# Down-projection sums by accumulating DMAs, and h made by GpSimd, in an attention and gated-FFN kernel

**Profile.** The page is one execution under the profiler, slowest core; times in us unless marked ns, Lnnn a source line. Parts: engine busy times, 40 slices in busy tenths (PEclk is TensorE's granted clock), DMA queues, the critical chain, the costliest instruction groups (busy, mean ns, idle before and its releaser), DMA issues.

```text
span 113.9 us, 2741 instructions; the slowest of 8 cores (112.7 to 113.9 us)
## 1 busy us (share of the span) xinstructions
PE 96.4 (85%) x954; PEld 80.4 (71%) x954; DVE 90.7 (80%) x228; ACT 79.9 (70%) x164; POOL 63.8 (56%) x76
## 2 busy tenths in 40 slices
PE   6960699697899999999999999999999999986500
PEld 6950588595569769858987999998876877764300
DVE  0006999999798957649877897999799899999991
ACT  3000447687536838975899999987999898969840
POOL 4003659999936904405344000066199999998781
PEclk9999557999999999999999999999999999999995
DMA  1899999999999999999500000000000000000014
GB/s 29 192 274 270 307 375 212 212 238 219 188 161 176 160 173 188 181 179 161 117 10 0 6 0 0 0 3 6 0 0 0 6 0 3 0 0 0 9 34 150
DMA packets 6286, 12.07 MB, mean 106 GB/s; under 512 B 256, under 2 KB 2944, under 8 KB 6144
## 3 DMA queue, kind: packets, MB, share of 16 engines
q0 software_dynamic: 2224, 5.51, 30.0%
q1 hardware_dynamic: 3088, 5.24, 16.0%
q10 hardware_dynamic: 960, 1.14, 4.1%
HBM read 16.87 MB, written 0.52 MB: 153 GB/s over the span
## 4 chain that ended last, share of the span: by engine, by line
PE 50%; DVE 24%; DMA 9%; issue 8%; ACT 6%; DVEq 0%; ACTq 0%
PE bank L1133 20%; DMA wqkv<-wqkv 9%; PE bank L1068 7%; PE bank L1041 7%; DVE bn L708 5%; PE bank L1229 5%; PE bank L1205 4%; PE bank L1005 4%; DVE xnT L733 3%; DVE u L774 3%; DVE ysum L774 3%; ACT y_part L540 2%; DVE absmax L814 2%; DVE g L774 1%; PE bank L1086 1%
## 5 line engine op out<-in xcount | busy, mean ns | idle before, releaser
L1133 PE MATMUL bank<-xnT,gate_up 128*128 128x256 f16 x224 | 30.4, 272 | 1.0 <-DVE u L774 0.6
L1133 PEld LDWEIGHTS bank<-xnT,gate_up 128*128 128x128 f16 x224 | 20.8, 97 | 5.9 <-DVE u L774 2.3
L774 DVE SCALAR_TENSOR_TENSOR g<-bank,gate_dq,g 128x256 f32<-128x256 f32 x37 | 17.7, 478 | 6.0 <-PE bank L1133 5.1
L398 POOL TENSOR_TENSOR ysum<-ysum,y_part 128x1024 f32<-128x1024 f32 (+1 forms) x10 | 20.3, 2030 | 0.9
L774 DVE SCALAR_TENSOR_TENSOR u<-bank,up_dq,u 128x256 f32<-128x256 f32 x37 | 17.5, 474 | 0.0
L1133 PE MATMUL bank<-h,down 128*128 128x256 f16 x112 | 16.0, 272 | 1.6 <-DVE ysum L774 0.7
L708 DVE BATCH_NORM_STATS2 bn<-x_rows 128x6 f32<-128x512 f32 x16 | 10.0, 676 | 8.4 <-DMA x_rows<-x 8.4
L404 POOL TENSOR_TENSOR h<-h 128x512 f16<-128x512 f32 x6 | 6.9, 1156 | 16.7 <-ACT h L561 16.7
L540 ACT ACTIVATE y_part<-bank,down_dq 128x256 f32<-128x256 f32 x34 | 14.1, 482 | 2.0 <-PE bank L1133 2.0
L1005 PE MATMUL bank<-ident,x_rows 128*128 128x128 f32 x64 | 10.0, 303 | 5.7 <-POOL x_rows L339 4.9
L1041 PE MATMUL bank<-xnT,wqkv 128*128 128x256 f16 (+1 forms) x72 | 12.7, 326 | 1.5 <-POOL wqkv L354 1.0
(11 more groups left out here) (123 smaller groups left out, 183.2 us busy)
## 6 DMA issues: line engine op xcount, KB each, us to landing
x_rows<-x SPq DMA_DIRECT2D x3, 1024.0 KB, 18.3
gate_up<-gate_up_q POOLq DMA_DIRECT2D x1, 2560.0 KB, 31.9
down<-down_q POOLq DMA_DIRECT2D x1, 1792.0 KB, 33.1
x_rows<-x SPq DMA_DIRECT2D x2, 512.0 KB, 9.3
gate_up<-gate_up_q POOLq DMA_DIRECT2D x1, 1024.0 KB, 19.8
wqkv<-wqkv ACTq DMA_DIRECT2D x1, 768.0 KB, 10.3
x_res<-xT SPq DMA_DIRECT2D x1, 512.0 KB, 27.0
wo<-wo SPq DMA_DIRECT2D x1, 256.0 KB, 21.1
```

Of the source, the lines that this page charges most:

```text
L398: nc.gpsimd.tensor_tensor(ysum[:, js[0]:], ysum[:, js[0]:], y_part[:, tile % Y_RING, js[0]:], ALU.add).then_inc(s["y_added"], 1)
L774: nc.vector.scalar_tensor_tensor(dst, ffn_out(item), scale, dst, ALU.mult, ALU.add).then_inc(s["dve_drained"], 1)
L1133: last = nc.tensor.matmul(ffn_out(item), w, moving, start=(part == 0), stop=(part == 1))
```

**Starting point.**

| quantity | value |
| --- | --- |
| device time, median of 3 runs | 115.63 us (115.60 to 115.64) |
| span of the profiled execution, slowest core | 113.9 us (cores 112.7 to 113.9) |
| busy over the span: TensorE, VectorE, ScalarE, GpSimd | 96.4, 90.7, 79.9, 63.8 us |
| busy in 88 to 96 us: TensorE, VectorE, ScalarE, GpSimd | 7.46, 7.25, 7.22, 7.86 us |
| busy in 100 to 104 us, the same | 3.18, 3.73, 2.90, 3.86 us |
| busy in 104 to 108 us, the same | 2.50, 4.00, 3.44, 3.34 us |
| share of the 16 DMA engines in 72 to 104 us | 0.00 to 0.01 |
| chain that ended last, by engine | TensorE 50%, VectorE 24%, DMA 9%, issue 8%, ScalarE 6% |

**Computes.**

```python
def attn(x, Wqkv, bqkv, Wo, bo):                # x: 1 x 2048 x 512, d = 128
    q, k, v = split(x @ Wqkv + bqkv)
    p = softmax(q @ k.T / sqrt(128))
    return (p @ v) @ Wo + bo

def ffn(x, gate, up, down):                     # int4 weights, scale by group of 128 inputs
    W = lambda q, s: (q.reshape(O, In // 128, 128) * s[:, :, None]).reshape(O, In)
    h = silu(x @ W(gate).T) * (x @ W(up).T)     # 512 -> 1792
    return h @ W(down).T                        # 1792 -> 512

xn = layernorm(x)
out = x + attn(xn) * silu(ffn(xn))
```

**Patch.** Down tiles 0, 1, 3 and 5 are summed in `early_sum`, tiles 2, 4 and 6 in `other_sum`. Tile 0 (ScalarE and VectorE), tile 1 (VectorE) and tile 2 (ScalarE) are written or added there by the engines; tiles 3 to 6 are drained to `y_part` and added by DMAs from SBUF to SBUF that accumulate, issued by GpSimd; a fifth such DMA adds `other_sum` to `early_sum`. Tile 7 starts `ysum`. Of tiles 8 to 11 VectorE adds j 0 and 1, GpSimd j 2 and 3; before, this held from tile 9. `early_sum` is added to `ysum` near the end, half by VectorE and half by GpSimd. For pairs 0 to 5 GpSimd makes the product h, its f16 hi part and the lo part, and silu is written to one of two SBUF buffers (before: SBUF for pair 0, a PSUM bank for the others). Pair 6 stays as it was, with semaphores of its own and VectorE's part placed two items later.

```diff
-POOL_Y = 8
+LATE_Y = 7
+JOINED_BY_DMA = {3: "early", 4: "other", 5: "early", 6: "other"}
...
-        return scaled_by_vector(item) or tile == 1 or tile >= OT - 2 or (tile > POOL_Y and at < 2)
+        return scaled_by_vector(item) or tile == 1 or tile >= OT - 2 or (tile > LATE_Y and at < 2)
...
-    return tile - FIRST_ADDED + 1
+    return tile - LATE_Y
+
+
+def joins(tile):
+
+    return 16 * sum(1 for t, into in JOINED_BY_DMA.items() if t <= tile and into == JOINED_BY_DMA[tile])
...
+        early_sum = sb("early_sum", [P, HT, OWN], F32)
+        other_sum = sb("other_sum", [P, HT, OWN], F32)
...
-        silu32 = sb("silu32", [P, 2, OWN], F32)
+        silu32 = sb("silu32", [P, 2, 2, OWN], F32)
...
-            return silu_ps.rearrange("p (b r) -> p b r", r=OWN) if u else silu32[:]
+            return silu32[:, u % 2] if u < PAIRS - 1 else silu_ps.rearrange("p (b r) -> p b r", r=OWN)
+
+        def y_of(tile):
+
+            if tile in (0, 1):
+                return early_sum
+            if tile == 2:
+                return other_sum
...
+            def join_y(tile):
+                into, landed = ((early_sum, "early_joined") if JOINED_BY_DMA[tile] == "early" else
+                                (other_sum, "other_joined"))
+                pool.wait_ge(*drained(("y", tile, HT - 1)))
+                if tile == 3:
+                    pool.wait_ge(*drained(("y", 1, HT - 1)))
+                elif tile > 4:
+                    pool.wait_ge(s[landed], joins(tile - 2))
+                pool.dma_start(into[:], y_part[:, tile % Y_RING], accum_op=ALU.add).then_inc(s[landed], 16)
+
+            def join_sums():
+
+                pool.wait_ge(s["early_joined"], joins(5))
+                pool.wait_ge(s["other_joined"], joins(6))
+                pool.dma_start(early_sum[:], other_sum[:], accum_op=ALU.add).then_inc(s["sums_joined"], 16)
+
             def add_y(tile):
-                js = [j for j in range(HT) if not drained_by_vector(("y", tile, j))]
-                pool.wait_ge(*drained(("y", tile, js[-1])))
-                if tile == FIRST_ADDED:
-                    pool.wait_ge(*drained(("y", tile - 1, HT - 1)))
+                pool.wait_ge(*drained(("y", tile, HT - 1)))
+                if tile == LATE_Y + 1:
+                    pool.wait_ge(*drained(("y", LATE_Y, HT - 1)))
                 else:
                     pool.wait_ge(s["y_added"], y_adds(tile - 1))
-                nc.gpsimd.tensor_tensor(ysum[:, js[0]:], ysum[:, js[0]:],
-                                        y_part[:, tile % Y_RING, js[0]:], ALU.add
+                nc.gpsimd.tensor_tensor(ysum[:, 2:], ysum[:, 2:], y_part[:, tile % Y_RING, 2:], ALU.add
                                         ).then_inc(s["y_added"], 1)
 
-            def h_lo(u):
+            def add_early_sum():
+
+                pool.wait_ge(s["sums_joined"], 16)
+                pool.wait_ge(s["y_added"], y_adds(OT - 3))
+                nc.gpsimd.tensor_tensor(ysum[:, 2:], ysum[:, 2:], early_sum[:, 2:], ALU.add
+                                        ).then_inc(s["y_added"], 1)
+
+            def make_h(u):
+                pool.wait_ge(s["silu_done"], u + 1)
+                for tile in (2 * u, 2 * u + 1):
+                    if tile in POOL_ADDS:
+                        pool.wait_ge(s["gu_added"], both_added(tile))
+                    else:
+                        pool.wait_ge(*drained(("u", tile, HT - 1)))
+                if u >= 2:
+                    pool.wait_ge(s["h_lo_ready"], u - 1)
+                nc.gpsimd.tensor_tensor(h32[:, u % 2], silu_of(u), u32[:, u % G_RING], ALU.mult
+                                        ).then_inc(s["h_ready"], 1)
+                if u >= H_RING:
+                    pool.wait_ge(*produced(("y", 2 * (u - H_RING) + 1, HT - 1)))
+                pool.wait_ge(s["h_ready"], u + 1)
+                nc.gpsimd.tensor_copy(h16[:, u % H_RING, 0], h32[:, u % 2]).then_inc(s["h_hi_ready"], 1)
                 pool.wait_ge(s["h_hi_ready"], u + 1)
                 nc.gpsimd.tensor_tensor(h16[:, u % H_RING, 1], h32[:, u % 2], h16[:, u % H_RING, 0],
...
-            for kp in range(KP):
-
-                if kp == 2:
-                    h_lo(0)
-
-
+            make_h(0)
             for u in range(MAIN, len(FFN_STEPS)):
                 if u < PAIRS:
-                    h_lo(u - 1)
+                    make_h(u - 1)
                 if u == MAIN:
                     add_gate_up(FIRST_Y)
                     add_gate_up(FIRST_Y + 1)
+                if u == PAIRS - 1:
+                    join_sums()
                 for tile in (2 * u - 4, 2 * u - 3):
-                    if u > MAIN and not drained_by_vector(("y", tile, HT - 1)):
+                    if tile in JOINED_BY_DMA:
+                        join_y(tile)
+                    if LATE_Y < tile < OT - 2:
                         add_y(tile)
+            add_early_sum()
...
-                    if tile - Y_RING >= FIRST_ADDED:
-                        act.wait_ge(s["y_added"], y_adds(tile - Y_RING))
+                    if tile - Y_RING in JOINED_BY_DMA:
+                        act.wait_ge(*joined(tile - Y_RING))
                     if tile in POOL_ADDS:
                         act.wait_ge(s["gu_added"], both_added(tile))
-                    dst = y_part[:, tile % Y_RING, at, :] if tile else ysum[:, at, :]
+                    dst = y_of(tile)[:, at, :] if tile in (0, 2, LATE_Y) else y_part[:, tile % Y_RING, at, :]
                     scale = down_dq[:, at, tile:tile + 1]
...
-            def h_hi(u):
-                act.wait_ge(s["h_ready"], u + 1)
-                if u >= H_RING:
-                    act.wait_ge(*produced(("y", 2 * (u - H_RING) + 1, HT - 1)))
-                nc.scalar.activation(h16[:, u % H_RING, 0], h32[:, u % 2], ACT.Copy
-                                     ).then_inc(s["h_hi_ready"], 1)
...
-                    dst = ysum[:, at, :]
-                    if tile == 1 or drained_by_vector(("y", tile - 1, at)):
+                    dst = y_of(tile)[:, at, :]
+                    if at >= 2 and tile == OT - 2:
+                        dve.wait_ge(s["y_added"], y_adds(OT - 2))
+                    else:
                         dve.wait_ge(*drained(("y", tile - 1, at)))
-                    else:
-                        dve.wait_ge(s["y_added"], y_adds(tile - 1))
...
-                nc.vector.tensor_tensor(h32[:, u % 2], silu_of(u), u32[:, u % G_RING], ALU.mult
-                                        ).then_inc(s["h_ready"], 1)
...
+                    if u == u_last + 1 and n == 2:
+                        dve.wait_ge(s["sums_joined"], 16)
+                        dve.wait_ge(*drained(("y", OT - 4, 1)))
+                        nc.vector.tensor_tensor(ysum[:, 0:2], ysum[:, 0:2], early_sum[:, 0:2], ALU.add
+                                                ).then_inc(s["early_added"], 1)
+                        dve.wait_ge(s["early_added"], 1)
                     if u == u_last + 1 and n == 2:
                         last_h_lo(1)
```

More of the change, by code:

```diff
@@ L135, in added_by_pool @@
     return kind != "y" and tile in POOL_ADDS and at == HT - 1
-FIRST_ADDED = 2
 def y_adds(tile):
-    return tile - FIRST_ADDED + 1
+    return tile - LATE_Y
+def joins(tile):
+    return 16 * sum(1 for t, into in JOINED_BY_DMA.items() if t <= tile and into == JOINED_BY_DMA[tile])
 def both_added(tile):
@@ L247, in build @@
             sum_inverted o_scaled o_transposed o_hi_ready o_lo_ready
-            attn_product attn_stored last_h_lo_ready dve_small ffn_product dve_drained act_drained
+            attn_product attn_stored early_joined other_joined sums_joined early_added last_h_ready last_h_hi_ready last_h_lo_ready dve_small ffn_product dve_drained act_drained
             gu_added silu_done h_ready h_hi_ready h_lo_ready y_added final_silu final_scaled
@@ L271, in silu_of, with joined @@
         def silu_of(u):
-            return silu_ps.rearrange("p (b r) -> p b r", r=OWN) if u else silu32[:]
+            return silu32[:, u % 2] if u < PAIRS - 1 else silu_ps.rearrange("p (b r) -> p b r", r=OWN)
[4 more added lines that the diff above has]
+                return other_sum
+            return ysum
+        def joined(tile):
+            return s["early_joined" if JOINED_BY_DMA[tile] == "early" else "other_joined"], joins(tile)
         def last_silu_at(j):
@@ L550, in silu @@
                     act.wait_ge(*drained(("g", 2 * u + 1, HT - 1)))
[L551 to L554, removed]
+                if u >= 2:
+                    act.wait_ge(s["h_ready"], u - 1)
                 nc.scalar.activation(silu_of(u), g32[:, u % G_RING], ACT.Silu).then_inc(s["silu_done"], 1)
-            def h_hi(u):
-                act.wait_ge(s["h_ready"], u + 1)
-                if u >= H_RING:
-                    act.wait_ge(*produced(("y", 2 * (u - H_RING) + 1, HT - 1)))
-                nc.scalar.activation(h16[:, u % H_RING, 0], h32[:, u % 2], ACT.Copy
```

(26 more changed lines are left out.)

**Estimate beforehand.** The prediction took GpSimd to pace the middle steps before the change and TensorE after it; 1.6 + 0.5 - 0.8 = 1.3 us off gave 114.3 us, with 8 chances in 10 for 113.2 to 115.7 us.

**Effect.** The kernel now needs 0.94% more time.

The changed kernel took 116.83 us (median of 4 runs, 116.35 to 117.02) where the kernel before took 115.63 us. The ratio is 1.0094 with a 95% interval of 1.0073 to 1.0114: slower by about 1.1 us. In some runs the cores of one die show a lower granted clock and the kernel takes some 11 us longer; such runs, one of 126.67 us of the kernel before among them, are in no median or ratio here. The profiled execution took 116.35 us, with a span of 114.5 us on its slowest core, core 5.

What follows compares the result with a forecast made beforehand.

Steps and rivals of the forecast that it cites:

- The tail was priced at 0.8 us: VectorE's tail: two more drains, 0.4 us each, plus 0.68 us side sum, less 0.68 us for h: 0.8 us later.
- the two delays: Tail: VectorE 0.8 us later, GpSimd ending near 108.8 instead of 107.62 us; overlapping, so 0.8 us charged once.
- GpSimd sets the pace: Middle steps: GpSimd goes round with no idle time, one step lasting about 5.95 us; the other engines have a little slack.
- Steps of 5.4 us paced by TensorE: Middle steps after the change: TensorE paces at 5.4 us, 0.55 us less in each of three steps, 1.6 us.
- 0.5 us from step 2 and the start of the softmax: Step 2 and softmax start, relieved of the same two operations, give perhaps 0.5 us together.
- GpSimd's own prices: GpSimd's new work: product at most 1.27 us, copy 1.16 us, 3.6 us per pair; DMA issues 1 us each.
- The rival that was given: Accumulating DMA issues hold GpSimd 1.5 us or more, steps stay 5.95 us, longer tail remains: 116.4 us; slower given 0.20.

**Why the prediction was wrong.**

The prediction said 114.3 us, in a range of 113.2 to 115.7 us; measured were 116.83 us, 1.0094 times the kernel before. The main cause of the loss is the way back into `ysum` of the sum kept aside, here the side sum: a last DMA, then an addition on VectorE and one on GpSimd. With these three left out, and all else of the change kept, the kernel took 114.66 us, 0.9903 times the kernel before.

- **The tail was priced at 0.8 us; this step failed.** It counted work alone: two drains more and 0.68 us for the side sum on VectorE, less its share of h. The first and the last of these were right: from the silu of pair 5 to VectorE's first lo part of h of the last pair it took 0.1 us more, where 0.8 less 0.68 us had been forecast. The side sum was mis-sized. From that lo part to the second, the kernel before needed 2.40 us, the change 3.6 us on six cores and 4.4 us on two; with 0.16 us more behind it, for which no cause was found, the tail costs 1.5 us on the six cores and 2.2 us on the two others, and the slowest core sets the time. The addition took 0.94 to 0.97 us instead of 0.68 us, as it ran into a GpSimd addition and ended 0.55 us after it, and it stood behind a wait of 0.3 us, on the two cores 1.05 to 1.12 us, for a DMA. This DMA was the step that the sum lacked altogether: it takes 4.5 us from issue to landing and can be issued only when GpSimd is through with h of pair 5 and the DMA of tile 6 has landed. On the slowest core that one took 5.3 us, and the two DMAs stand in the chain that ended last.
- **Removing one of these costs doesn't remove the loss.** With nobody waiting for the last DMA the ratio was 1.0069, as the addition then began sooner inside a GpSimd addition, took 1.14 us and ended where it had ended before. With VectorE's addition moved behind the last h it was 1.0062: there it took 1.44 us on five cores, and on three VectorE waited 0.9 us for GpSimd. With VectorE's half left out it was 1.0049, since VectorE then waited 0.9 us, on four cores 1.7 to 1.8 us, for GpSimd's fifth addition. The forecast had GpSimd's chain end 0.7 us after the point where VectorE needs it, and charged the two delays once, as they overlap. That they overlap was right, and it is why taking VectorE's half away alone brought so little.
- **"GpSimd sets the pace" of the middle steps; wrong.** That it was busy 5.86 of 6.00 us with no idle time was read as a limit. Its own round took 5.93 us, a little less than the step: it was catching up by 0.07 us a step, so the step was set elsewhere and GpSimd was only the next limit. With the additions taken off it by DMA, but product and hi part of h of pairs 1 to 5 left to VectorE and ScalarE, GpSimd was busy 2.94 and 2.51 us of a step and the step still took 6.00 us. What shortens the step is that these two operations leave VectorE and ScalarE. Which of the two it is wasn't tried. The chain of waits of the kernel before points to VectorE's product, which stands in it in both steps of 6.00 us from pair 3 to pair 5 on six of eight cores and takes 0.60 us of VectorE's time, as much as a step got shorter. That the relief of GpSimd was needed as well is likely by its round of 5.93 us, but no run shows it.
- **Steps of 5.4 us paced by TensorE; right in size, in two steps of three.** From the silu of pair 3 to that of pair 5 the change took 10.81 us instead of 12.00 us, and TensorE was busy in all of it: 1.2 us won where 1.6 us had been forecast. The step from pair 2 to pair 3 took 5.78 us before and after; before the change it was already short, so there was less to win.
- **0.5 us from step 2 and the start of the softmax; not there, and wrong in sign for step 2.** From the first exponential to VectorE's last subtraction the softmax took 11.39 to 11.40 us instead of 11.41 us, so it gave nothing. The silu of pair 1 came 0.3 us sooner, but that of pair 2 0.35 us later than before. With h of pair 1 back on VectorE and ScalarE it came just as late, so where h is made isn't the cause. The trace shows one of VectorE's additions for tile 5 starting 0.47 us after the end of the drain that it follows, where it was 0.14 us before, and GpSimd's additions and the silu waiting in turn; why stays open.
- **GpSimd's own prices were right or better.** An issue took 0.9 us (estimated 1), the copy 0.61 us (1.16), h of a pair 3.2 us with gaps (3.6). The rival that was given, issues of 1.5 us and more with steps at 5.95 us, didn't happen; that its 116.4 us lies near the result is luck.

In sum: 0.85 us were won up to the silu of pair 5 (25.93 to 25.07 us on core 0, from the start of VectorE's last softmax subtraction) and 1.5 to 2.2 us were lost behind it, so 0.6 us net on six cores and 1.4 us on the two others of the profiled run. The measured 1.1 to 1.2 us lies between.

**What to carry to other kernels.**

A partial sum that is kept aside has to come back, and here its way back cost more than all the steps had won: ask when the last DMA can be issued, when it lands, and which engine without slack takes it in. A DMA that adds in SBUF holds GpSimd for 0.9 us only, but it is a latency of 4.5 us and more in a chain. To fold such sums well before the tail is the change that follows from this; it wasn't tried. And an engine that is busy all of a step need not set the step: before trading its work, ask what the step would be with that engine idle.

**What the runs showed of the hardware.**

- VectorE's addition with both inputs in SBUF (512 columns, f32) took 0.69 us alone, and 0.97, 1.14 and 1.44 us when it began inside a GpSimd addition of the same size, each time ending 0.54 to 0.55 us after GpSimd's end. The GpSimd addition that followed took 1.53 or 1.65 us instead of 1.27 us. The drains from PSUM (478 ns) weren't touched.
- An accumulating DMA of 512 KB from SBUF to SBUF took 4.5 to 4.6 us from issue to landing when it was alone to the end, as the last one in the whole change, and up to 7.5 us when another was under way for part of the time. 0.85 to 0.96 us of it was GpSimd's issue. On core 5 the DMA engines moved 205 GB/s at a share of 1.08 with one of them under way (102 to 103 us) and 188 GB/s at 1.04 with two (91 to 92 us): a second one brought no more bytes, which fits the longer times.
- Whether the DMA of tile 6 landed before or after GpSimd came to wait for it made a step of 0.8 us between cores of one run: GpSimd issued the last DMA 28.98 to 29.02 us after the start of VectorE's last softmax subtraction on six cores, and 29.76 and 29.82 us after it on two.
